# Macaron block with attention: the exponential's scale from a register of ScalarE, and TensorE's outermost loop over pairs of heads written out

## What was changed

The exponential's scale is read once into a register of ScalarE, from the first partition of the tile, and each of the 4096 activations names that register in place of the 128x1 tile. TensorE's loop over pairs of heads becomes a loop of the program that writes the kernel, so its seven iterations stand one behind another in TensorE's code; the inner loops stay.

```diff
@@ -1015,7 +1015,7 @@
                     unit(NQB - 2 + r, r, (NQB // 2) * h + NQB // 2 - 1, edge=True)
 
             head(0, 0, 0)
-            with pe.Fori(0, HEADS // 2 - 1) as half:
+            for half in range(HEADS // 2 - 1):
                 head(2 * half + 1, 1, half)
                 head(2 * half + 2, 0, half + 1)
             head(HEADS - 1, 1, HEADS // 2 - 1, last=True)
@@ -1029,6 +1029,8 @@
         def _(a):
 
             a.activation(warm[:], m.ident[:, 0:1], ACT.Exp)
+            exp_scale = ctx.enter_context(a.register("at_exp_scale"))
+            a.reg_load(exp_scale, m.exp_scale[0:1, 0:1].bitcast(U32))
 
             def copy_sums(u):
 
@@ -1051,7 +1053,7 @@
 
                         wait(a, s_weighted, QUADS * u + t // 4 - 3)
                     a.activation(probs[:, t % 16, :], ps_exp[:, place(t) % 3, :], ACT.Exp,
-                                 scale=m.exp_scale[:]).then_inc(s_emptied, 1)
+                                 scale=exp_scale).then_inc(s_emptied, 1)
                     if t == 4 and not first:
                         copy_sums(u - 1)
```

## What the kernel has to compute

```python
q = (x @ w_q.T).reshape(b, s, H, HD)
k = (x @ w_k.T).reshape(b, s, H, HD)
v = (x @ w_v.T).reshape(b, s, H, HD)
q = _apply_rope(q, cos, sin)
k = _apply_rope(k, cos, sin)
att = jnp.einsum('bqhd,bkhd->bhqk', q, k) / jnp.sqrt(jnp.asarray(HD, x.dtype))
att = jax.nn.softmax(att, axis=-1)
y = jnp.einsum('bhqk,bkhd->bqhd', att, v).reshape(b, s, H * HD)
return y @ w_o.T
```

## Where the time went without the edit

| | |
|---|---|
| median of 3 runs | 3433.88 us (3432.26 to 3434.17) |
| the profiled execution's own time | 3429.5 us |
| its span | 3427.7 us |
| PE busy | 3181.7 us (93%) |
| DVE busy | 3042.8 us (89%) |
| ACT busy | 2697.6 us (79%) |
| POOL busy | 491.7 us (14%) |
| mean granted TensorE clock | 0.978 |

### Its profile

How to read it: one execution, slowest core, us unless ns; L and a number is a source line. 1 busy time by engine, 2 the same in 40 slices (tenths; PEclk the granted TensorE clock), 3 DMA queues, 4 the chain that set the end, 5 groups by cost and what they waited for, 6 DMA issues and landing times. The chain is left out here.

```text
span 3427.7 us, 92631 instructions
## 1 busy us (share of the span) xinstructions
PE 3181.7 (93%) x30630; PEld 1253.7 (37%) x30630; DVE 3042.8 (89%) x3827; ACT 2697.6 (79%) x4854; POOL 491.7 (14%) x741
## 2 busy tenths in 40 slices
PE   4999869999989999999999999999999999997999
PEld 2666532233323322333233223323332333325666
DVE  7998569999989998999899899989998999946887
ACT  1222338999999999999999899999999999992222
POOL 5555320000000000000000000000000000004555
PEclk9999978999999999999999999999999999999999
DMA  2000110000000000000000000000000000000000
GB/s 94 0 0 0 49 58 15 12 17 13 15 16 11 16 13 16 10 16 12 16 10 17 12 15 11 16 16 11 15 13 16 10 16 13 11 5 2 15 15 18
DMA packets 66569, 56.30 MB, mean 16 GB/s; under 512 B 21264, under 2 KB 64016, under 8 KB 66320
## 3 DMA queue, kind: packets, MB, share of 16 engines
q1 hardware_dynamic: 66320, 52.61, 5.1%
HBM read 39.45 MB, written 12.58 MB: 15 GB/s over the span
## 5 line engine op out<-in xcount | busy, mean ns | idle before, releaser
L1088 DVE TENSOR_REDUCE at_maxes<-at_ps_max 128x1 f32<-128x1024 f32 x2048 | 2389.1, 1218 | 170.9 <-PE at_ps_max L915 142.6
L1053 ACT ACTIVATE at_probs<-at_ps_exp,exp_scale 128x512 f32<-128x512 f32 x4096 | 2429.8, 734 | 112.1 <-PE at_ps_exp L924 92.0
L924 PE MATMUL at_ps_exp<-at_q_exp,keys 50*128 50x512 f16 x4096 | 1345.5, 388 | 122.5 <-ACT at_probs L1053 91.1
L944 PE MATMUL at_ps_sum<-at_probs,vh 128*32 128x256 f32 (+1 forms) x15360 | 1290.0, 408 | 0.3 <-ACT at_probs L1053 0.3
L915 PE MATMUL at_ps_max<-keys,at_q_max 48*128 48x512 f16 x4096 | 1222.3, 388 | 34.8 <-DMA at_q_max<-q_parts 18.3
L924 PEld LDWEIGHTS at_ps_exp<-at_q_exp,keys 50*128 50x128 f16 x4096 | 355.1, 93 | 1225.3 <-ACT at_probs L1053 1105.0
L944 PEld LDWEIGHTS at_ps_sum<-at_probs,vh 128*32 128x32 f32 x15360 | 303.0, 108 | 548.5 <-issue 465.8
L882 POOL TENSOR_TENSOR at_scaled<-at_neg,at_unit_part 128x4 f32<-128x4 f32 x128 | 25.7, 201 | 2474.5 <-DVE at_neg L1080 2474.5
L460 PE MATMUL ffn_ps_gu<-w_gu,ffn_x_turned 128*128 128x352 f32 x1024 | 335.3, 471 | 2.8 <-ACT ffn_x_turned L517 2.8
L527 ACT COPY ffn_h_turned<-ffn_ps_h 128x512 f32<-128x512 f32 x64 | 37.6, 587 | 361.6 <-PE ffn_ps_h L480 361.6
L915 PEld LDWEIGHTS at_ps_max<-keys,at_q_max 48*128 48x128 f16 x4096 | 217.8, 94 | 54.4 <-DVE at_maxes L1088 33.6
(11 more groups left out here) (115 smaller groups left out, 1533.1 us busy)
## 6 DMA issues: line engine op xcount, KB each, us to landing
at_q_exp<-at_shift_t SPq DMA_DIRECT2D x1024, 0.5 KB
at_q_max<-q_parts SPq DMA_DIRECT2D x256, 32.0 KB
at_q_exp<-q_parts SPq DMA_DIRECT2D x256, 32.0 KB
x<-in_x SPq DMA_DIRECT2D x4, 1024.0 KB, 11.7
q_parts<-pj_parts SPq DMA_DIRECT2D x16, 256.0 KB, 2.3
k_parts<-pj_parts SPq DMA_DIRECT2D x16, 256.0 KB, 2.4
keys<-k_parts SPq DMA_DIRECT2D x32, 128.0 KB
at_q_max<-q_parts SPq DMA_DIRECT2D x256, 16.0 KB
```

Source lines behind the costliest of these rows:

```text
L924: pe.matmul(ps_exp[:, place(t) % 3, :], keys[row:row + ROWS + SHIFT, k, t // 2 * P:(t // 2 + 1) * P], q_exp[row:row + ROWS + SHIFT, r, :], ...
L944: mm = pe.matmul(ps_sum[32 * i:32 * i + VW, lo:hi], vh[:, vslot, key_tile(t), :], probs[:, t % 16, lo:hi], start=(q == 0), stop=(q == QUAD ...
L1053: a.activation(probs[:, t % 16, :], ps_exp[:, place(t) % 3, :], ACT.Exp, scale=m.exp_scale[:]).then_inc(s_emptied, 1)
L1088: v.tensor_reduce(maxes[:, slot, p // 4, p % 4:p % 4 + 1], ps_max[:, p % 2, :], AX.X, ALU.max).then_inc(s_reduced, 1)
```

## Expected

ScalarE was taken to bound attention's units, with VectorE next at 19.0 to 19.1 us. From 3434 us, 77 for shorter units and 37 for back edges came off, giving 3320 us, range 3298 to 3370.

## Timing with the edit

Faster: a run takes 4.2% less time than it did.

The changed kernel took 3290.1 us (median; 3289.35 to 3291.03) beside 3434.03 us: ratio 0.9582, 95% interval 0.9565 to 0.9598.

A forecast was written before the change was run, and what follows sets the result against it.

The forecast's parts named there:

- ScalarE as the bound before: In attention, ScalarE's exponentials and copies, about 19.8 us less some overlap, bound each 19.7 us unit; VectorE needs about 19.0.
- The exponential gets about 0.1 us shorter: In ScalarE's attention exponentials, dropping the per-partition scale fetch saves about 0.1 us each, leaving ScalarE under 17 us a unit.
- VectorE takes over as the bound at 19.0 to 19.1 us a unit: In attention after the change, VectorE's maxima (2389.1/128 = 18.7 us) plus about 0.35 us of small operations set each unit.
- The gain from shorter units: Across attention's 128 units, about 0.6 us saved in each, 77 us in all.
- The back edges go: In TensorE's outermost loop, writing out seven iterations removes six back edges of 7.3 us: 44 us, of which 37 counted.
- some is made up later: After TensorE's back edges, part of the lost time is recovered, so 37 of the 44 us were counted.
- The other side: TensorE waits 7.3 us at each of 14 written-out heads, register gains nothing: 3492 us; chance of slower 0.03.
- Sum: For the whole kernel, 3434 - 77 (shorter units) - 37 (back edges) = 3320 us.
- about 3392 us: Whole kernel time that remains if the scale register brings nothing.

## Afterwards

### Why the direction held, the next bound was wrong, and the gain was 30 us larger than forecast

The prediction was 3320 us with a range of 3298 to 3370; the kernel took 3290.1 us, from 3434.03 us.

**The main cause.** Attention is 128 units, each one head and 512 queries. Before the change ScalarE, with its 32 exponentials a unit, bounded every one of them; in an undisturbed stretch it was busy 158.7 of 160 us (the window's columns are TensorE, its weight load, VectorE, ScalarE, GpSimd):

```profile
1340.00:1500.00 160.00, 154.28 (x1764) 48.62 (x1756) 152.80 (x148) 158.72 (x279) 5.04 (x25) 1.00 0.05 15
```

The register made each exponential shorter (mean 734 to 598 ns), and TensorE's sequence became the bound: the unit went from 19.60 to 18.90 us, 128 times. With the register alone the kernel took 3341.8 us beside 3431.4 us, 90 us less. The other part is the six back edges of TensorE's outermost loop, the branches from its end to its start: with the loop alone written out the kernel took 3383.2 us beside 3431.4 us, 48 us less.

**ScalarE as the bound before: right.** With every maximum narrowed, so that VectorE's reductions took 1090 ns instead of 1218, the kernel before stayed within 0.3% (ratio 0.9985), and the unit stayed at 19.60 us.

**The exponential gets about 0.1 us shorter: right in what counts.** Its duration fell by 136 ns, but what a saturated engine gains is the distance between two starts. ScalarE's exponentials in the timeline of the kernel before, and five of the changed kernel's behind its copy of ps_sum, where the banks were ready:

```profile
1399.82 6.54 ACT L1053 ACTIVATE at_probs<-at_ps_exp,exp_scale 128x512 f32<-128x512 f32 x11
...
1406.83 5.49 ACT L1053 ACTIVATE at_probs<-at_ps_exp,exp_scale 128x512 f32<-128x512 f32 x9
```

```profile
1512.09 2.56 ACT L1055 ACTIVATE at_probs<-at_ps_exp 128x512 f32<-128x512 f32 x5
```

The five take 2.56 us, of which the last is 0.60: 0.49 us apart. In the kernel before that distance was 0.58 to 0.59 us. So about 0.09 to 0.1 us each, or some 3 us of ScalarE's time a unit. The Trainium skill, page "ScalarE: Activation LUTs", section "What ACT_TABLE_LOAD costs", says that each 128x1 operand fetched by pointer adds about 93 ns to an activation. The distance between starts agrees with that; the durations differ by more.

**VectorE takes over as the bound at 19.0 to 19.1 us a unit: the step that failed.** The prediction divided VectorE's busy time on the maxima, 2389.1 us, by the 128 units and called that its need. But a reduction of 1.22 us can start before the one ahead of it has ended. When another engine holds the starts 1.16 us apart, VectorE looks busy throughout, and that spacing enters its busy time. This was so before: ps_exp has three banks for the scores that ScalarE reads, ScalarE let TensorE fill one every 0.58 us, so scores for a maximum came every 1.16 us, twice that:

```profile
1411.38 13.99 DVE L1088 TENSOR_REDUCE at_maxes<-at_ps_max 128x1 f32<-128x1024 f32 x12
```

(13.99 - 1.22)/11 = 1.16 us apart, in VectorE's timeline of the kernel before. In the changed kernel:

```profile
1498.79 12.54 DVE L1090 TENSOR_REDUCE at_maxes<-at_ps_max 128x1 f32<-128x1024 f32 x11
```

(12.54 - 1.21)/10 = 1.13 us, at 1214 ns each where it was 1218. So VectorE had been paced, without an idle time that the profile shows. Its real need is an estimated 18.3 us: 16 times 1.13 is 18.1, and two small operations a unit come on top. TensorE's own sequence for a pair of exponentials, one maximum and eight products takes 1.11 us, start to start, in the changed kernel's timeline:

```profile
1502.61 0.39 PE L924 MATMUL at_ps_exp<-at_q_exp,keys 50*128 50x512 f16 x1
1502.61 0.60 PE L915 MATMUL at_ps_max<-keys,at_q_max 48*128 48x512 f16 x2
1502.84 0.38 PE L924 MATMUL at_ps_exp<-at_q_exp,keys 50*128 50x512 f16 x1
1503.14 0.64 PE L944 MATMUL at_ps_sum<-at_probs,vh 128*32 128x256 f32 x8
1503.71 0.39 PE L924 MATMUL at_ps_exp<-at_q_exp,keys 50*128 50x512 f16 x1
```

That the bound went to TensorE and not to VectorE was shown from both sides. With the maxima narrowed in the changed kernel it took 3291.3 us, as before that edit; with a quarter of the columns cut off most of TensorE's products with the values it took 3241.8 us. TensorE's work is not the whole 18.90 us, though: once a unit it waits 0.67 us for a bank of ps_exp that ScalarE empties only after its copy of ps_sum (the products' sums), which leaves 18.2 us of TensorE's own, about what VectorE needs. What that wait is worth was not tested. That the forecast's 19.0 us came near the 18.90 us is luck: it is VectorE's paced busy time, and the unit is TensorE's. The gain from shorter units was forecast at 77 us. It came to 91 us as the stretch of the exponentials shows it (2508.8 us with the loop written out alone, less 2417.9 of the changed kernel), or 88 us if the register comes first (2559.2 us before, less 2471.2 with the register alone).

**The back edges go: right, and too small.** The forecast took 7.3 us for each of six from one wait of GpSimd, 44 us, and then took 7 us off since "some is made up later". Both steps were low. A back edge costs two waits of TensorE at "issue", 3.35 + 1.60 us at the one that was looked at, and then a time at about half clock (granted clock 0.51 from 1320 to 1325 us). It lengthens two units, there to 26.44 and 20.21 us for 19.60, which one longest wait does not show. One small operation of GpSimd starts once a unit; its starts give, for each edge and its two units together, 7.1 to 9.9 us over undisturbed ones, 48.0 us for the six. The edge from which the forecast read 7.3 us was the dearest of them, since the unit behind it took 22.07 us. With the loop alone written out the medians fell by 48 us and the stretch of the exponentials by 50.4. So nothing was made up; ScalarE, busy 158.7 of 160 us, had nothing to make it up with.

The Trainium skill, page "Runtime: NRT & Kernel Launch", section "Instruction fetch mechanics", says that instructions are fetched ahead in sequence only and that a taken branch to a target outside the window has to wait for its fetch. The traces agree in this: the six branches back over 16 units stood 4.6 to 6.0 us at "issue", and those of the inner loops, back over two units, show no such wait. That it is the fetch and not something else in the branch was not tested.

**The other side did not come.** The prediction's worst case was that the longer code would make TensorE wait at the start of each head written out. In attention the longest wait of TensorE in the changed kernel is 0.7 us.

**Sum.** In the stretch of attention the units and the back edges gave 91 + 50 us (88 + 53 in the other order), where 77 + 37 were forecast. That is 27 of the 30 us, in the first order about half from each term; the rest is that the medians are 144 us apart where the stretches are 141. The prediction also named about 3392 us as what would be left if the register brought nothing; its own terms give 3390 (all of the 44 us) or 3397 (the 37 counted), and the kernel with the loop alone written out took 3383.2 us.

### What to carry to other kernels

An engine's busy time can be more than its need when its instructions can overlap: take its need from the distance of starts where its inputs are known to be ready, and check whether that distance is a multiple of another engine's, here 2 x 0.58 = 1.16 us. When the bounding engine gets faster, look at two successors and not one; here TensorE's own work (18.2 us a unit, and 0.67 us of waiting) and VectorE's (about 18.3 us) were nearly alike. A scale that is the same for all partitions cost less from a register than from a tile, about 0.1 us for each exponential. A back edge of a long loop body on the engine that feeds the others cost its time in full, both where ScalarE was the bound (48 us for six) and where TensorE was (53 us, with the register in place).

### What the runs showed of the hardware that was not expected

- An exponential of 128x512 with its scale in a register takes 598 ns, 12 ns more than a copy of that shape (586); with the scale in a 128x1 tile it takes 734.
- VectorE's reductions of 128x1024 can start 1.13 us apart at 1.21 us each. At a spacing of 1.16 us the profile shows no idle time, so a wait of 30 ns for each is invisible in it.
- After TensorE had stood for 3.35 us and, soon after, for 1.60 us, the 5 us windows had a granted clock of 0.51, then 0.80, then full speed.
